# Linear recurrence moved from a stage of its own into the first feed-forward layer of a fused kernel (8 cores)

## The chip, the cores and the metric

One Trainium2 chip, 8 cores, each running the same program on its own batch element (2048 tokens of 1024 channels). The metric is the device time in microseconds of the slowest core. Three runs of the kernel before gave 2253.14, 2260.35 and 2260.65 us, median 2260.35. Nothing crosses cores, so one core's trace tells the whole program.

## The reference, cut to what matters

```python
xn = _layernorm(x)
s = recurrent(xn)        # branch 1
g = _silu(two_layers(xn))  # branch 2
x = x + s * g
# branch 1, per head of 64 channels (16 heads), after projections r, k, v, g and a decay d:
def step(S, inp):
    kv = k_t[..., :, None] * v_t[..., None, :]
    y = einsum('bhi,bhij->bhj', r_t, S + u * kv)
    return (d_t[..., None] * S + kv, y)
yn = groupnorm(y) * ln_w + ln_b
s = (yn * silu(g)) @ Wo
# branch 2, twice (l = 0, 1):
x = x + local_attention(shift_token(x)) @ wo      # window 512, 8 heads
h = layernorm(shift_token(x)) @ w1 + b1           # 1024 -> 2 * 2730
a, g = split(h);  x = x + (a * gelu(g)) @ w2 + b2  # 2730 -> 1024
```

The two branches depend only on xn until the last line: the recurrence can be computed at any time between its projections and the end.

## The kernel before, in words

Every engine runs a list of instructions written out by hand, in order, and waits on semaphores; no planner is involved. An instruction that waits holds back everything behind it on its engine. SP (SyncE) and POOL also issue the DMAs, in the same order-bound way. The stages, one after the other on every engine (`tensor_program`, `vector_program`, ... at the end of the file):

- P0: layer norm of x, turned to channels-on-partitions (`xn`).
- P1 (`pe_p1`, matmuls of L787 and L811): r, k, v, gate and decay of the recurrence, in four tiles of 512 tokens. The products kk, rq, v and gate go to DRAM (`kk_d`, `rq_d`, `v_d`, `g2x_d`), stored by SP. POOL centres the values (L657) into two buffers, each free again when SP's store of it has landed. In the last tile SP issues the first loads of P2 (`sync_p2_first`) ahead of the last stores of `v_d` and `g2x_d`.
- P2 (`pe_p2`, `dve_p2`, `act_p2`, `pool_p2`, `sync_p2`): the recurrence over 16 chunks of 128 tokens. A chunk takes on TensorE 8 transposes of kk (L973), 16 score matmuls with 64 rows (L981; even and odd heads alternate, so neighbours sit on different halves of the rows), 16 state updates (L994), 32 output matmuls of 64 columns (L1008, L1010) and 8 transposes of the result (L1022): 80 in all. VectorE masks scores, updates the state, sums, normalises and gates; ScalarE copies, squares and takes Ln and Exp of the variance; POOL makes `dvv` (L1162) and applies ln_w and ln_b (L1168, L1170). Buffers are double or triple. During P2, POOL's loads of the attention weights (`pool_prefetch`: wqkv L1241, 3 MB) run.
- Then for l = 0, 1: attention (`pe_attn`: first the front of window 0, L1294 and L1298, then 16 steps), and the feed-forward. `w1_order` writes down its first part: 22 inner tiles p of 128 channels by four token tiles t, each unit (p, t) 16 matmuls into two PSUM banks (L1849), a Gelu on ScalarE (L1860) and one operation on VectorE (L1867); its first units are mixed with the end of attention and the layer norm. A unit may start when the unit two before it is through VectorE. Then `pe_w2`: 16 blocks b (two halves of 11 inner tiles by 8 output tiles) by four t, each unit 11 matmuls into one of four banks (L1979) and one operation on VectorE. All 22 inner tiles (`h4`) are kept. w1 has a ring of four loads, w2 of six in the same memory, issued by POOL.
- P6: the second half of w2 of layer 1, the gate, `Wo` and the output.

## Time and profile before

| what | us |
|---|---|
| median of 3 runs | 2260.35 (2253.14 to 2260.65) |
| the profiled execution | 2256.41 |
| its span on the slowest core (core 7) | 2254.9 |
| spans of the 8 cores | 2240.1 to 2254.9 |
| mean granted TensorE clock | 0.924 to 0.929 of full speed |
| TensorE busy | 1903.8 (84%) |
| VectorE busy | 1186.8 (53%) |
| ScalarE busy | 841.5 (37%) |
| POOL busy | 381.7 (17%) |

Rows give an operation by engine and source line; "PEld" is TensorE's weight load, "SPq" a DMA issue of SP. A clock of 1.00 is 2.4 GHz and 0.50 is 1.2 GHz. A matmul's own duration is its latency; as matmuls overlap, the distance between two starts is what one costs.

### The profile page before, as it was taken

The numbers are of one execution on the slowest core, as the hardware profiler recorded it, in microseconds if no ns is written. First come the engines' busy times: TensorE is split into PE (matmuls) and PEld (weight loads), VectorE is DVE, ScalarE is ACT, GpSimd is POOL, SyncE is SP. The second block draws the span as 40 slices with busy tenths as digits, with TensorE's granted clock in tenths as the row PEclk, the third lists the DMA queues.
The fourth block names the chain that finished last, engine by engine and source line by source line (L and its number), as shares of the span: only waits on it lengthen the run. The fifth ranks groups of instructions, "written<-read, shape, count | busy, mean of one in ns | idle before, by whom it ended". The sixth has DMA issues, their size and how long they took to land.

```text
span 2254.9 us, 31423 instructions; the slowest of 8 cores (2240.1 to 2254.9 us)
## 1 busy us (share of the span) xinstructions
PE 1903.8 (84%) x10176; PEld 867.3 (38%) x10176; DVE 1186.8 (53%) x1813; ACT 841.5 (37%) x1546; POOL 381.7 (17%) x397
## 2 busy tenths in 40 slices
PE   2689898943458998679999999889958899999998
PEld 1233333323433443224444444334423344444444
DVE  6687887747987663652222223676554322222455
ACT  5233242323447888322112102488853111120122
POOL 1001101035760004530000000000254200001000
PEclk9799999975568999889999999999988999999999
DMA  9611011265521001004222225100100222224344
GB/s 217 109 43 52 34 54 41 88 134 118 145 66 29 11 1 29 10 1 66 38 38 35 44 35 94 29 11 1 29 1 10 47 38 38 38 35 78 94 159 159
DMA packets 93166, 129.38 MB, mean 57 GB/s; under 512 B 41712, under 2 KB 59248, under 8 KB 93008
## 3 DMA queue, kind: packets, MB, share of 16 engines
q0 software_dynamic: 28784, 71.02, 17.9%
q1 hardware_dynamic: 64224, 56.35, 8.3%
q8 instruction: 88, 1.44, 0.3%
q14 instruction: 70, 0.57, 0.1%
HBM read 156.41 MB, written 29.36 MB: 82 GB/s over the span
## 4 chain that ended last, share of the span: by engine, by line
PE 66%; DVE 11%; issue 9%; ACT 6%; DMA 3%; POOL 3%; SPq 1%; DVEq 0%; ACTq 0%; POOLq 0%
PE ps L1849 25%; PE pw L1979 10%; PE pw L787 4%; PE ps L2037 3%; PE pw L1298 3%; PE pw L811 3%; PE pw L1350 2%; PE pw L2061 2%; PE ps L1331 2%; DMA arena<-v_d 2%; DVE arena L546 2%; PE pw L1294 2%; DVE arena L1578 2%; PE ps L1336 2%; POOL arena L1824 2%
## 5 line engine op out<-in xcount | busy, mean ns | idle before, releaser
L1849 PE MATMUL ps<-arena 128*128 128x512 bf16 x2816 | 620.0, 382 | 33.1 <-DVE arena L1867 33.1
L1849 PEld LDWEIGHTS ps<-arena 128*128 128x128 bf16 x2816 | 275.2, 98 | 377.4 <-issue 48.2
L1867 DVE SCALAR_TENSOR_TENSOR arena<-ps,arena 128x512 bf16<-128x512 f32 x176 | 131.6, 750 | 464.7 <-ACT arena L1860 464.7
L1860 ACT ACTIVATE arena<-ps,arena 128x512 bf16<-128x512 f32 x176 | 120.9, 687 | 521.7 <-PE ps L1849 521.6
L1979 PE MATMUL pw<-arena 128*128 128x512 bf16 x1056 | 228.2, 379 | 0.0
L1474 ACT ACTIVATE arena<-ps,arena 128x512 bf16<-128x512 f32 (+1 forms) x448 | 203.6, 525 | 13.7 <-PE ps L1336 11.7
L1979 PEld LDWEIGHTS pw<-arena 128*128 128x128 bf16 x1056 | 103.3, 98 | 124.6
L811 PE MATMUL pw<-arena 128*128 128x512 bf16 x512 | 129.0, 402 | 7.6 <-ACT arena L723 6.4
L1836 POOL DMA_DIRECT2D arena<-w1p x44 | 23.5, 536 | 652.2 <-PE ps L1849 416.7
L1298 PE MATMUL pw<-arena 128*128 128x512 bf16 x512 | 127.1, 393 | 1.2 <-DVE arena L1995 1.2
L787 PE MATMUL pw<-arena 128*128 128x512 bf16 x512 | 125.5, 402 | 0.0
L546 DVE SCALAR_TENSOR_TENSOR arena<-ps,arena 128x512 bf16<-128x512 f32 x160 | 113.4, 741 | 20.9 <-PE ps L759 20.9
L1578 DVE TENSOR_TENSOR arena<-arena 32x512 bf16<-32x512 bf16 x256 | 110.7, 432 | 5.5 <-DVE arena L1588 0.5
L1350 PE MATMUL pw<-arena 128*128 128x512 bf16 x448 | 73.3, 305 | 45.2 <-DVE arena L1620 42.7
L1992 DVE TENSOR_TENSOR arena<-arena,pw 128x512 f32<-128x512 f32 x64 | 44.1, 689 | 106.1 <-PE pw L1979 106.1
L1824 POOL TENSOR_SCALAR arena<-arena 128x512 bf16<-128x512 f32 x64 | 81.2, 1277 | 109.8 <-DVE arena L1815 109.8
L1331 PE MATMUL ps<-arena 64*128 64x512 bf16 (+1 forms) x448 | 83.9, 310 | 11.9 <-ACT arena L1474 9.5
L759 PE MATMUL ps<-arena 32*128 32x512 bf16 x160 | 52.8, 412 | 44.7 <-DVE arena L546 40.3
L1620 DVE TENSOR_TENSOR arena<-pw,arena 64x512 bf16<-64x512 f32 x64 | 44.1, 688 | 81.1 <-ACT arena L1489 78.6
L2074 ACT ACTIVATE arena<-arena 128x512 f32<-128x512 f32 x32 | 20.2, 630 | 165.5 <-DVE arena L2091 165.5
L2037 PE MATMUL ps<-arena 128*128 128x512 bf16 x352 | 77.9, 379 | 0.0
L811 PEld LDWEIGHTS pw<-arena 128*128 128x128 bf16 x512 | 48.3, 102 | 75.2 <-issue 30.8
(178 smaller groups left out, 2629.8 us busy)
## 6 DMA issues: line engine op xcount, KB each, us to landing
arena<-w1p POOLq DMA_DIRECT2D x44, 512.0 KB, 5.2
arena<-w2p POOLq DMA_DIRECT2D x32, 352.0 KB, 5.7
arena<-x POOLq DMA_DIRECT2D x16, 512.0 KB, 4.0
out<-arena SPq DMA_DIRECT2D x16, 512.0 KB, 2.7
arena<-x SPq DMA_DIRECT2D x3, 2048.0 KB, 23.5
arena<-wqkv POOLq DMA_DIRECT2D x2, 3072.0 KB, 25.2
kk_d<-arena SPq DMA_DIRECT2D x32, 128.0 KB, 2.5
rq_d<-arena SPq DMA_DIRECT2D x32, 128.0 KB, 2.5
```

What stands on the lines that cost most here:

```text
L546: e.e.scalar_tensor_tensor(m.zb[q % 2][:, (ct % 4) * TS:(ct % 4 + 1) * TS], m.pb[n % 2], m.vecs[MIX[f]][:, ct:ct + 1], m.xx[:, ct * TS:(ct ...
L787: i = t.matmul(m.pb[4 + bank_at(u, 2 * ct + j)], m.W["w_" + nm][:, k * C + ct * 128:k * C + ct * 128 + 128], m.oper[OPER[nm]][:, k * TS:(k ...
L811: i = t.matmul(m.pb[4 + bank_at(u, 16 + j)], m.oper[nm][:, k * TS + ts_ * 128:k * TS + ts_ * 128 + 128], m.W["w_" + nm][:, k * C + nh * 51 ...
L1298: i = t.matmul(bank, m.lay[l].wq[:, o:o + 128], m.xn_at(k, w * 512, 512, sh), start=(k == 0), stop=(k == 7))
L1331: t.matmul(m.pb[S_BANK + 2 * (j % 2) + hh][:, 0:n], kf[r0:r0 + 64, ic * 512 + (kt % 4) * 128:ic * 512 + (kt % 4 + 1) * 128], m.lay[l].aq[r ...
L1474: e.e.activation(m.lay[l].at[g % 2][hh][:, o:o + n], m.pb[S_BANK + 2 * (j % 2) + hh][:, 0:n], AF.Exp, scale=m.lay[l].rk8[:, c:c + 1]).then ...
L1578: i = e.e.tensor_tensor(m.lay[l].t2[r:r + 32, :], x[x0:x0 + 32, :], m.lay[l].rope[w % 2][x0:x0 + 32, 1024 * j + 512:1024 * j + 1024], ALU. ...
L1824: e.e.tensor_scalar(m.xn_at(ct, t * 512, 512), y.scr[i % 3], y.lngv[:, ct:ct + 1], y.lnbv[:, ct:ct + 1], ALU.mult, ALU.add).then_inc(s("g_ ...
L1849: i = e.e.matmul(m.pb[2 * (n % 2) + a], y.w1[p % 4][:, k * 256 + a * 128:k * 256 + a * 128 + 128], m.xn_at(k, t * 512, 512), start=(k == 0 ...
L1867: e.e.scalar_tensor_tensor(y.h4[p][:, t * 512:(t + 1) * 512], m.pb[2 * (n % 2)], y.b1v[:, 2 * p:2 * p + 1], y.ggb[n % 2], ALU.add, ALU.mul ...
L1979: i = t.matmul(m.pb[4 + n % 4], m.lay[l].w2[r][:, k * 128:(k + 1) * 128], m.lay[l].h4[11 * half + k][:, tt4 * 512:(tt4 + 1) * 512], start= ...
L2037: i = t.matmul(m.ps[2 + co % 2], m.w2h[:, co * 1408 + k * 128:co * 1408 + (k + 1) * 128], m.lay[1].h4[11 + k][:, tt4 * 512:(tt4 + 1) * 512 ...
```

## The change: what it does

P2 is no stage any more. After P1 all engines go straight on to the attention of layer 0. The recurrence is cut into six stages a chunk, and one stage follows each unit of layer 0's feed-forward, from the unit w1 (0, 2) on: `pe_rec`, `act_rec`, `dve_rec` and `pool_rec` are called after unit n with q = n - REC_FROM, and chunk and stage are the quotient and remainder of q by 6. The result of chunk c is turned two chunks later, so the last of 108 stages lies in chunk place 17. From REC_FROM there are 144 units (36 of w1, 32 of w2, 44 of w1, 32 of w2).

To make room, `h4` of layer 0 has 11 tiles instead of 22: w1 for tiles 0 to 10, w2 of the first half, w1 for tiles 11 to 21 into the same memory, w2 of the second half. w2 of layer 0 uses PSUM banks 0 to 3 like w1, and the recurrence has banks 4 to 7. Its buffers become mostly single; `dvec` and `e3` go to DRAM and come back; the power -0.5 of the variance is taken on POOL (two small operations) instead of Ln and Exp on ScalarE; the scores of one group of four heads, all even or all odd, follow each other. SP issues no load of the recurrence in P1. SP's loads of the recurrence start when layer 0's last layer norm is through (`g_z1` 32). wqkv of layer 0 is loaded in eight pieces from inside P1's last tile, at POOL's 27th of 32 value operations, and attention starts when all eight have landed.

The last inner tile has 42 real channels of 128. Both layers now make its a and gate parts in one matmul group of 8 instead of two (`pe_w1_tail`), with a 64-row copy more on VectorE; in w2's second half of layer 0 its 11th matmul is done for two token tiles at once on the two halves of the rows.

```diff
--- before.py
+++ after.py
+        y.h4 = [m.b(T) for _ in range(11)] * 2
+        rec0 = m.off
...
+        self.absb = m.b(2 * C)
+        self.dvv = m.f(C)
+        self.sq2 = self.dvv
+        self.ysb = m.f(C)
...
+        if n == 8 * NT - 6:
+            pool_prefetch(e, m, s)
...
-        if u + 1 == NT:
-            sync_p2_first(e, m, s)
...
+    e.wait_ge(s("p1_oper"), 10 * NT)
+    pool_rope(e, m, s, 0, 0)
+    e.wait_ge(s("p1_rku"), 8 * NT)
+    e.wait_ge(s("p1_dm"), 8 * NT)
+    for b in range(2):
+        e.wait_ge(s(f"p1_krst{b}"), 32 * 4 * NT)
+    pool_wq(e, m, s, 0)
...
+T_BANK, A_BANKS, Y_BANKS = 4, (5, 6, 7, 5), (6, 7)
+STAGES = 6
...
+    sy = e.e
+    e.wait_ge(s("g_z1"), 32)
+    e.wait_ge(s("g_stm"), 64)
+    e.wait_ge(s("a_om"), 32)
+    sy.dma_start(out=m.dvr, in_=m.d["dvec_d"]).then_inc(s("p2_small"), 16)
+    sy.dma_start(out=m.e3r, in_=m.d["e3_d"]).then_inc(s("p2_small"), 16)
+    wait_p1_stored(e, s)
+    sync_chunk(e, m, s, 0)
+    sync_chunk(e, m, s, 1)
+    sy.dma_start(out=m.lnw_rep, in_=m.d["lnw_rep"]).then_inc(s("p2_small"), 16)
+    sy.dma_start(out=m.lnb_rep, in_=m.d["lnb_rep"]).then_inc(s("p2_small"), 16)
+    sync_gate(e, m, s, 0)
+    for c in range(NC + 2):
+        if c >= 2:
+            sync_yt(e, m, s, c - 2)
+        if 1 <= c < NC:
+            sync_gate(e, m, s, c)
+        if c + 2 < NC:
+            sync_chunk(e, m, s, c + 2)
...
+    if a == 0:
+        e.wait_ge(s("p2_yt"), c - 2)
+    elif a == 3:
+        e.wait_ge(s("p2_msk"), 4 * c + 1)
+    else:
+        e.wait_ge(s("p2_ysb"), 2 * (c - 1) + a)
+    for hh in range(4):
+        h = A_HEADS[a][hh]
+        ct, r0 = h // 2, 64 * (h % 2)
+        i = t.matmul(m.pb[A_BANKS[a]][:, hh * 128:(hh + 1) * 128], KK[r0:r0 + 64, ct * 128:(ct + 1) * 128],
+                     RQ[r0:r0 + 64, ct * 128:(ct + 1) * 128], start=True, stop=True)
+    i.then_inc(s("p2_am"), 1)
...
+def pe_rec_out(e, m, s, c, half):
     t = e.e
-    RQ, V = m.rqc[c % 3], m.vc[c % 3]
-    y = m.pw[1]
-    e.wait_ge(s("p2_msk"), 4 * (c + 1))
+    RQ, V = m.rqc[c % 2], m.vc[c % 2]
+    y = m.pb[Y_BANKS[half]]
+    e.wait_ge(s("p2_msk"), 4 * c + 2 + 2 * half)
     e.wait_ge(s("p2_sbf"), 2 * c + 2)
-    e.wait_ge(s("p2_ysb"), c)
-    for h in range(16):
-        ct = h // 2
-        t.matmul(y[:, h * 64:(h + 1) * 64], m.absb[c % 2][:, h * 128:(h + 1) * 128], V[:, h * 64:(h + 1) * 64],
-                 start=True, stop=False)
-        i = t.matmul(y[:, h * 64:(h + 1) * 64], RQ[:, ct * 128:(ct + 1) * 128],
-                     m.Sbf[c % 2][:, h * 64:(h + 1) * 64], start=False, stop=True)
+    for h in range(8 * half, 8 * half + 8):
+        ct, o = h // 2, (h % 8) * 64
+        t.matmul(y[:, o:o + 64], m.absb[:, h * 128:(h + 1) * 128], V[:, h * 64:(h + 1) * 64], start=True, stop=False)
+        i = t.matmul(y[:, o:o + 64], RQ[:, ct * 128:(ct + 1) * 128], m.Sbf[:, h * 64:(h + 1) * 64], start=False, stop=True)
...
+def pe_rec(e, m, s, q):
+    c, st = stage(q)
+    if c < NC:
+        if st == 0:
+            pe_rec_keys(e, m, s, c)
+            pe_rec_scores(e, m, s, c, 0)
+        elif st == 1:
+            pe_rec_scores(e, m, s, c, 1)
+            pe_rec_scores(e, m, s, c, 2)
+        elif st == 2:
+            pe_rec_scores(e, m, s, c, 3)
+        elif st == 3:
+            pe_rec_update(e, m, s, c)
+        elif st == 4:
+            pe_rec_out(e, m, s, c, 0)
+        else:
+            pe_rec_out(e, m, s, c, 1)
+    if st == 4 and 2 <= c < NC + 2:
+        pe_rec_turn(e, m, s, c - 2)
...
+def act_rec(e, m, s, q):
+    c, st = stage(q)
+    if st == 0 and c < NC:
+        act_rec_state(e, m, s, c)
+    if st == 1 and c < NC:
+        act_rec_keys(e, m, s, c)
+    if st == 1 and 1 <= c < NC + 1:
+        act_rec_squares(e, m, s, c - 1)
+    if st == 5 and 2 <= c < NC + 2:
+        act_rec_turned(e, m, s, c - 2)
...
+def dve_rec(e, m, s, q):
+    c, st = stage(q)
+    if q == 0:
+        dve_rec_zeros(e, m, s)
+    if st == 0 and 1 <= c < NC + 1:
+        dve_rec_y(e, m, s, c - 1, 1)
+    if c < NC and st == 1:
+        dve_rec_mask(e, m, s, c, 0)
+    if c < NC and st == 2:
+        dve_rec_mask(e, m, s, c, 1)
+        dve_rec_mask(e, m, s, c, 2)
+    if st == 2 and 1 <= c < NC + 1:
+        dve_rec_sums(e, m, s, c - 1)
+    if c < NC and st == 3:
+        dve_rec_mask(e, m, s, c, 3)
+    if st == 3 and 1 <= c < NC + 1:
+        dve_rec_norm(e, m, s, c - 1)
+    if c < NC and st == 4:
+        dve_rec_state(e, m, s, c)
+    if st == 5 and 1 <= c < NC + 1:
+        dve_rec_gated(e, m, s, c - 1)
+    if c < NC and st == 5:
+        dve_rec_y(e, m, s, c, 0)
...
+    if st == 3 and 1 <= c < NC + 1:
+        e.wait_ge(s("p2_red"), c)
+        gp.tensor_scalar(m.st2, m.st2, 1.0 / 64, GN_EPS, ALU.mult, ALU.add).then_inc(s("p2_rs"), 1)
+        e.wait_ge(s("p2_rs"), 2 * c - 1)
+        e.wait_ge(s("consts_v"), CONSTS_V)
+        gp.tensor_tensor(m.st2, m.st2, m.cc[-0.5].broadcast_to([128, 16]), ALU.pow).then_inc(s("p2_rs"), 1)
+    if st == 3 and c < NC:
+        wait_chunk_loaded(e, s, c)
+        e.wait_ge(s("p2_red"), c)
+        gp.tensor_tensor(heads16(m.dvv), heads16(m.vc[c % 2]),
+                         m.dvr[:, c * 16:(c + 1) * 16].unsqueeze(2).broadcast_to([128, 16, 64]),
+                         ALU.mult).then_inc(s("p2_dv"), 1)
+    if st == 4 and 1 <= c < NC + 1:
+        e.wait_ge(s("p2_nrm"), c)
+        gp.tensor_tensor(m.ysb, m.ysb, m.lnw_rep, ALU.mult).then_inc(s("p2_aff"), 1)
+        e.wait_ge(s("p2_aff"), 2 * c - 1)
+        gp.tensor_tensor(m.ysb, m.ysb, m.lnb_rep, ALU.add).then_inc(s("p2_aff"), 1)
...
+def units(l):
+    out = list(W1_ORDER)
+    if l == 0:
+        at = W1_STEP[11, 0] - 88
+        out = out[:at] + [("w2", b, t) for b in range(8) for t in range(4)] + out[at:]
+        out += [("w2", b, t) for b in range(8, 16) for t in range(4)]
+    return out
+UNITS = units(0)
+REC_FROM = next(n for n, x in enumerate(UNITS) if x == ("w1", 0, 2))
...
+def pe_w1_tail(e, m, s, l, t):
+    y = m.lay[l]
+    p, n = TAIL, 88 * l + W1_STEP[TAIL, t]
+    e.wait_ge(s(f"g_w1{p % 4}"), 16 * (W1_LOADS[p % 4] * l + p // 4 + 1))
+    e.wait_ge(s("g_z1"), 8 * (4 * l + t + 1))
+    e.wait_ge(s("g_h4"), n - 1)
+    e.wait_ge(s("g_gg"), n - 1)
+    for k in range(8):
+        i = e.e.matmul(m.pb[2 * (n % 2)], y.w1[p % 4][:, k * 128:k * 128 + 128], m.xn_at(k, t * 512, 512),
+                       start=(k == 0), stop=(k == 7))
+    i.then_inc(s("g_w1m"), 2)
...
+    if l == 0 and p >= 11:
+        e.wait_ge(s("g_w2m"), 28 + t + 1)
+    if p == TAIL:
+        h = y.h4[p][:, t * 512:(t + 1) * 512]
+        e.e.scalar_tensor_tensor(h[0:64, :], m.pb[2 * (n % 2)][0:64, :], y.b1v[0:64, 2 * p:2 * p + 1],
+                                 y.ggb[n % 2][0:64, :], ALU.add, ALU.mult).then_inc(s("g_tail"), 1)
+        e.wait_ge(s("g_tail"), 4 * l + t + 1)
+        e.e.tensor_copy(h[64:128, :], h[0:64, :]).then_inc(s("g_h4"), 1)
+        return
...
+        if l == 0 and n >= REC_FROM:
+            pe_rec(e, m, s, n - REC_FROM)
...
+    e.wait_ge(s("g_z1"), 32)
+    e.wait_ge(s("g_stm"), 64)
+    e.wait_ge(s("a_om"), 32)
+    e.e.dma_start(out=m.maskR, in_=m.d["maskA"]).then_inc(s("p2_mask"), 16)
+    e.wait_ge(s("p2_small"), 64)
+    for n, x in enumerate(UNITS):
+        if n >= REC_FROM:
+            pool_rec(e, m, s, n - REC_FROM)
+        if x[0] == "w1" and x[2] == 3:
+            p = x[1]
+            if p + 4 <= 10 or 11 <= p <= 17:
+                pool_w1(e, m, s, 0, p + 4)
+            for b in {7: (0,), 8: (1,), 9: (2,), 10: (3, 4, 5), 18: (8,), 19: (9, 10), 20: (11,), 21: (12, 13)}.get(p, ()):
+                pool_w2(e, m, s, 0, b)
+        elif x[0] == "w2" and x[2] == 3:
+            b = x[1]
+            for nb in {0: (6,), 1: (7,), 8: (14,), 9: (15,)}.get(b, ()):
+                pool_w2(e, m, s, 0, nb)
+            if b in (6, 7):
+                pool_w1(e, m, s, 0, b + 5)
+            if b == 7:
+                pool_w1(e, m, s, 0, 13)
+                pool_w1(e, m, s, 0, 14)
...
+def w2_slot(l, b):
+    return (b + 5) % 6 if l == 0 and b < 8 else (b - 5) % 6 if l == 0 else (b + 3) % 6
...
+    bank = 0 if l == 0 else 4
+    for k in range(10 if half else 11):
+        i = t.matmul(m.pb[bank + n % 4], m.lay[l].w2[r][:, k * 128:(k + 1) * 128],
+                     m.lay[l].h4[11 * half + k][:, tt4 * 512:(tt4 + 1) * 512], start=(k == 0), stop=(k == 10))
+    if not half:
         i.then_inc(s("g_w2m"), 1)
-def dve_w2(e, m, s, l, b):
+    elif tt4 % 2:
+        for x in range(2):
+            rows = slice(64 * x, 64 * x + 64)
+            tx = tt4 - 1 + x
+            t.matmul(m.pb[bank + (n - 1 + x) % 4], m.lay[l].w2[r][rows, 1280:1408], m.lay[l].h4[TAIL][rows, tx * 512:(tx + 1) * 512],
+                     start=False, stop=True).then_inc(s("g_w2m"), 1)
...
     pe_p1(e, m, s)
-    pe_p2(e, m, s)
     for l in range(2):
         pe_attn(e, m, s, l)
         pe_first(e, m, s, l)
-        for b in range(16 if l == 0 else 8):
-            pe_w2(e, m, s, l, b)
+    for b in range(8):
+        for tt4 in range(4):
+            pe_w2(e, m, s, 1, b, tt4)
...
```

## Rows read from the trace of the kernel before

**Rows 1.** Windows by stage: span, busy us of PE, PEld, DVE, ACT, POOL (instructions), clock, DMA.
```profile
476.00:666.00 190.00, 87.37 (x1292) 70.43 (x1293) 154.35 (x170) 77.70 (x114) 117.30 (x51) 0.60 0.55 120
666.00:952.00 286.00, 235.76 (x1337) 102.84 (x1335) 178.59 (x372) 201.82 (x421) 62.99 (x72) 0.92 0.07 14
952.00:1274.00 322.00, 305.44 (x1393) 135.88 (x1391) 86.74 (x119) 71.24 (x103) 32.52 (x39) 0.97 0.22 36
1274.00:1426.00 152.00, 151.85 (x704) 68.64 (x702) 46.08 (x64) 20.25 (x32) 8.74 (x15) 1.00 0.36 57
```

**Rows 2.** The chain of waits in order of time: start, us, what.
```profile
485.57 35.41 DMA arena<-v_d
...
951.60 3.47 PE ps L1849 x16
...
1001.30 272.60 PE ps L1849 x1248
1273.91 151.96 PE pw L1979 x704
...
1708.75 3.48 PE ps L1849 x16
```

**Rows 3.** Timeline of P1's end: start, us, engine, line, [idle before <- releaser].
```profile
444.67 0.23 POOL L654 TENSOR_SCALAR arena<-arena 128x8 f32<-128x8 f32 x1 [0.36 <-DVE arena L592]
...
459.50 1.04 POOL L657 TENSOR_TENSOR arena<-arena 128x512 bf16<-128x512 f32 x1 [11.14 <-DMA v_d<-arena]
...
461.38 13.39 PE L811 MATMUL pw<-arena 128*128 128x512 bf16 x48 [6.38 <-ACT arena L723]
```

**Rows 4.** DMA issues by tensor: KB each, median us from issue to landing; one long issue.
```profile
arena<-w1p POOLq DMA_DIRECT2D x44, 512.0 KB, 5.2
...
arena<-wqkv POOLq DMA_DIRECT2D x2, 3072.0 KB, 25.2
...
485.57 18.18 SPq L934 DMA_DIRECT2D arena<-v_d  x1
```

**Rows 5.** Timeline of PE: front and first scores of layer 1's attention.
```profile
1427.03 3.62 PE L1298 MATMUL pw<-arena 128*128 128x512 bf16 x16 [1.18 <-DVE arena L1995]
...
1455.59 0.39 PE L1331 MATMUL ps<-arena 64*128 64x512 bf16 x2
```

**Rows 6.** Timeline of the small matmuls, at low clock and at full clock.
```profile
590.11 0.24 PE L1008 MATMUL pw<-arena 128*128 128x64 bf16 x1
590.16 0.24 PE L1010 MATMUL pw<-arena 128*128 128x64 bf16 x1
...
610.56 0.20 PE L1008 MATMUL pw<-arena 128*128 128x64 bf16 x1
...
610.89 0.19 PE L1010 MATMUL pw<-arena 128*128 128x64 bf16 x1
...
2233.19 0.61 PE L2054 MATMUL ps<-arena 128*128 128x128 bf16 x8 [2.94 <-DVE arena L2102]
2233.64 3.62 PE L2061 MATMUL pw<-arena 128*128 128x512 bf16 x16
```

**Rows 7.** Timeline where the feed-forward of layer 0 becomes dense.
```profile
1000.07 1.82 POOL L1824 TENSOR_SCALAR arena<-arena 128x512 bf16<-128x512 f32 x2 [0.71 <-DVE arena L1815]
...
1001.30 8.99 PE L1849 MATMUL ps<-arena 128*128 128x512 bf16 x29 [10.01 <-DVE arena L1867]
1007.64 0.69 ACT L1860 ACTIVATE arena<-ps,arena 128x512 bf16<-128x512 f32 x1 [15.51 <-PE ps L1849]
```

**Rows 8.** Groups by line: count, busy us, mean ns, idle before.
```profile
L1867 DVE SCALAR_TENSOR_TENSOR arena<-ps,arena 128x512 bf16<-128x512 f32 x176 | 131.6, 750 | 464.7 <-ACT arena L1860 464.7
...
L1170 POOL TENSOR_TENSOR arena<-arena 128x1024 f32<-128x1024 f32 x16 | 48.7, 3046 | 2.3
...
L1168 POOL TENSOR_TENSOR arena<-arena 128x1024 f32<-128x1024 f32 x16 | 39.9, 2492 | 67.4 <-DVE arena L1117 67.4
...
L654 POOL TENSOR_SCALAR arena<-arena 128x8 f32<-128x8 f32 x32 | 7.4, 232 | 364.8 <-DVE arena L592 364.6
```

647 lines of the change are left out of this document (303 added, 344 removed).

## The prediction

> **What bounds the kernel now.** I read the windows by stage first, then the chain of waits in order of time, then the timelines where stages meet. The windows [rows 1] show two kinds of stage. In the feed-forward of layer 0 TensorE is busy 305 of 322 us and then 152 of 152, at clock 0.97 and 1.00, while VectorE is busy a quarter of the time, ScalarE a fifth and POOL a tenth. In P2, from 476 to 666 us, TensorE is busy 87 of 190 us at clock 0.60, VectorE 154, POOL 117, ScalarE 78: P2 is a chain between engines, with VectorE fullest. The reader is to see that the first stage has just the idle VectorE, ScalarE and POOL time that the second needs. The chain of waits [rows 2] says the same: two unbroken pieces of TensorE, 272.6 us of w1 (1248 matmuls, 0.218 us each) and 152.0 us of w2 (704, 0.216 each), and in P2 a wait of 35.4 us for a load of v_d. So the time should be about the time outside P2, plus what TensorE needs for the recurrence inside the dense stage, plus what the new seams cost.
>
> **The change part by part.** All is summed against the profiled execution, 2256.41 us with a span of 2254.9 (the 1.5 us around it stay).
>
> 1. End of P1. Before, POOL stood 11.1 us for a store of v_d behind the loads that SP had issued, TensorE 6.4 us behind that, and its next 48 matmuls took 13.4 us instead of 48 x 0.216 = 10.4 [rows 3]. Those loads are gone. TensorE's last matmul of P1, at 461.4 + 13.4 = 474.8, could come 9.4 us earlier, at 465.4. New on POOL is the prefetch ahead of its 27th value operation, that is at 444.7 [rows 3]: one rope load and eight pieces of wqkv. Behind these nine issues wait POOL's last six value operations, ScalarE's copies of the values two further on, and, four banks on, TensorE; nine issues at the 0.5 to 1 us of such an instruction are 5 to 9 us, and the slack is about 7. I take P1's end at 468, between 465 and 478.
>
> 2. wqkv is on the path now. Before, it loaded under P2 and its landing cost nothing; now attention waits for all of it. One issue of 3072 KB took 25.2 us [rows 4]. Last issued near 450 and preceded by 512 KB of rope, it would land at about 470 to 476, with 2 MB of SP's stores of v_d and g2x_d running beside it. That the two kinds of queue hinder each other is seen in the SP issue that took 18.2 us while wqkv was in flight [rows 4]; so the bound above is 474 + 18 = 492, and below it is P1's end, 466. I take 474, as the stores are a few MB and their own data the same in both kernels. TensorE is then idle some 6 us before.
>
> 3. Attention of layer 0. Layer 1 has the same attention without a P2 around it: front at 1427.03, scores at 1455.59, first w1 at 1708.75 [rows 2, 5], in all 281.7 us. For layer 0 I add 4 us, since after an idle stretch TensorE starts at about half clock (the 3 us of part 1 for 48 matmuls [rows 3]). First w1: 474 + 281.7 + 4 = 759.7 instead of 951.6 [rows 2]: -191.9 us. Bounds: -200 (landing at 466) and -174 (at 492).
>
> 4. The recurrence on TensorE. At full clock eight 128-column transposes took 2233.64 - 2233.19 = 0.45 us, 0.056 each; 64-column matmuls came every 0.030 us (610.56 to 610.89, eleven steps) and every 0.05 at low clock [rows 6]. A chunk then costs 2 x 0.45 for transposes, 16 x 0.056 = 0.90 for scores (they no longer alternate between row halves, so they don't overlap), 32 x 0.030 = 0.96 for outputs and 16 x 0.030 = 0.48 for updates: 3.24, times 16 chunks 51.8 us. A second way: P2's 87.4 us at clock 0.60 [rows 1] are 52.4 at full clock. With 3 us for 112 changes of group I take +55. Bounds: 45, if part of the P2 figure is latency, and 104, double price, if each costs what it did at low clock.
> The Trainium skill, "TensorE: Matmul & The Clock Gate", section "Back-to-back issue gap", gives about 81 ns a matmul for a stream of weight load and 128-column matmul; the trace has 56 ns in p6's transposes [rows 6]. By the page the 512 such matmuls would add 512 x 0.025 = 13 us more and the sum would be 2128; I follow the row.
>
> 5. What hides the rest. P2 used 154/16 = 9.6 us of VectorE a chunk, 7.3 of POOL and 4.9 of ScalarE [rows 1]. Six units of w1 with their stages take TensorE 6 x 3.49 + 3.2 = 24.2 us, six of w2 6 x 2.37 + 3.2 = 17.5. VectorE has 6 x 0.75 = 4.5 of its own [rows 8] in w1, so 14.1 of 24.2; in w2 about the same of 17.5; POOL 7.3. None is the bound by busy time. What could be late is the in-order chain: sums in stage 2, power on POOL, norm in stage 3, ln_w and ln_b on POOL (2.5 + 3.0 us [rows 8]), gate in stage 5. From TensorE's end of the unit of stage 2, in w1: sums done at 4.1, power 4.9, norm 7.4 (behind the unit and a mask), POOL 12.9; VectorE comes to the gate at 3 x 4.03 + 0.7 + 0.75 = 13.5. So it doesn't wait. In w2: norm done at 5.9, POOL at 11.4, VectorE at the gate at 9.4: it waits 2, and the outputs made after it reach their bank-release about when TensorE wants the bank. Behind the waiting gate on VectorE stand the next units' additions, and TensorE has four banks for them. I take +3 over the 5 chunks in w2. The power isn't in this trace: it lies between POOL's small operation of 0.23 us and its 3.0 us on 1024 elements [rows 8]; I take 0.6, as it has 16 elements.
>
> 6. Start of the recurrence. POOL's last layer norm ends at 1001.9; the first unit before REC_FROM ended at about 1007.6, slowly, after a 10 us idle of TensorE [rows 7]. SP's loads begin at 1001.9 and need some 6 us; VectorE's clearing of the state comes behind that unit's own operation, near 1010.6. TensorE waits 3 us, and the clock rises later by 2: +5, between 2 and 12.
>
> 7. Tail tile and seams. w1 saves 8 matmuls in 4 units of each layer: 2 x 32 x 0.218 = -14.0. w2 of layer 0 saves 16 of 352: -3.5. In the tail a unit is 1.7 us while Gelu, product and copy are 2.2, and before w2's second half all 88 units must be through VectorE: +3. The ring: p = 11 is loaded when b = 6 is done, with b = 7 (4 x 2.9 = 11.6 us) to cover 5.2 us [rows 4] and up to 3 of POOL's lag: 0, and 5 if POOL is later. wqkv of layer 1 is issued after b = 9, 54 us ahead of need: 0.
>
> Sum: -191.9 + 55 + 3 + 5 - 17.5 + 3 = -143.4, so 2256.4 - 143.4 = 2113. The median of the runs is 3.9 above the profiled execution; I add half and say 2115.
>
> **The rivals.**
>
> Late VectorE and POOL. If the power costs 3 us or POOL's operations slow VectorE's, the gate comes late in every chunk: about 3 us more in each of 5 chunks in w2 and 2 in 11 in w1, less the 3 counted: +34, 2149. For it: L1170 runs 3.0 where L1168, the same form, has 2.5 [rows 8]. Against: half of VectorE's time is free. In the extreme the recurrence is not hidden at all and the change doesn't do what it says; that takes 143/108 = 1.3 us more in every stage.
>
> Late wqkv. Landing at 492 to 500 instead of 474: 2133 to 2141. For it the 18.2 us issue [rows 4], against it that the rows of stores are long.
>
> Dear small matmuls: 104 instead of 52 us, 2167. Against it the full-clock rows [rows 6].
>
> Slower than before: the clock falls in the feed-forward. If TensorE pauses in each stage for VectorE or POOL, it may be granted 1.2 GHz as in P2 (0.60 [rows 1]), where it also had work between pauses. The stage has 424.6 + 55 = 480 us of dense matmuls; each us at half clock costs another. From 143/480 = 30% of it at low clock on, nothing is gained; half of it would give 2115 + 240 = 2355. Against it: the pauses of P2 were longer than its work, here about 3.5 us of w1 stand between stages of 0.5.
> The Trainium skill, "TensorE: Matmul & The Clock Gate", section "HAM oscillation — how this bites in real kernels", warns of this: bursts between idle gaps can bring the low clock back again and again. The trace agrees for P2; no row shows it in a dense stage.
>
> **How the numbers follow.** Forecast (2095 to 2135): 0.62. Late VectorE and POOL 0.11, late wqkv 0.10, dear matmuls 0.05, slower 0.07, and 0.05 for below 2095 (matmuls at 45, early landing). The time is the likeliest's, 2115. The range 2090 to 2160 holds the first three and leaves out dear matmuls, the slow clock and part of the low side. Within 0.5% (11 us, about what a measurement of this kernel can tell) of 2260 lies almost nothing: same 0.01, faster 0.92, slower 0.07.
>
> **What would show it.** Parts 1 and 2: start of the attention's front at 466 to 480, and what ended TensorE's idle time before it (the wqkv DMA or P1's gate). Part 3: first w1 near 760. Part 4: in the windows of the feed-forward, TensorE's busy time up by 50 to 60 us at clock 0.97 or more, w2's end near 1289. Part 5: idle of TensorE behind masks, gate or bank releases under 10 us in all; the power's duration. Part 6: the first stage's wait. Part 7: L1849 with 64 matmuls fewer. Wrong would be a clock under 0.9 there, a stage-by-stage idle of 1 us, or an attention that begins after 490.

## The result and the profile after

The changed kernel takes 2162.1 us (median of 5 runs), the kernel before 2260.35: ratio 0.957, 95% interval 0.955 to 0.959. The profiled execution has a span of 2158.6 us on core 7. I had said 2115, with 2090 to 2160: the gain is 98 us instead of 145, and the time lies 2 us outside the range. From here on the time of a kernel is the median of those runs alone in which no die was held at a lower clock, which is 2160.1 us for the changed kernel.

The windows by stage of the kernel after, columns as in [rows 1]. The cuts are the first w1 of layer 0, its first w2, the w1 between its two w2 halves, the second half, layer 1 up to its w2, and the end.

```profile
759.00:961.27 202.27, 174.89 (x1154) 82.69 (x1152) 111.20 (x137) 61.12 (x86) 75.75 (x53) 0.92 0.34 71
961.27:1077.58 116.31, 101.91 (x779) 50.03 (x775) 79.76 (x92) 25.79 (x31) 57.86 (x36) 0.97 0.38 82
1077.58:1245.76 168.18, 165.31 (x1071) 78.37 (x1069) 92.36 (x107) 50.27 (x69) 65.04 (x42) 0.99 0.39 77
1245.76:1323.67 77.91, 75.97 (x352) 31.54 (x353) 22.56 (x33) 19.86 (x32) 7.49 (x13) 1.00 0.50 86
1323.67:1926.68 603.01, 538.33 (x2705) 236.61 (x2705) 264.26 (x497) 273.98 (x526) 90.04 (x108) 0.95 0.14 24
1926.68:2158.60 231.92, 223.05 (x1089) 98.42 (x1087) 103.94 (x131) 36.02 (x49) 19.40 (x33) 0.99 0.41 119
```

P2 is gone as predicted. The two rows to look at are the first, where TensorE stands 27 of 202 us, and the second: 116.3 us for 32 w2 units with their stages, where part 5 has 17.5 us for six, so 93 for all, and 3 for waits: 96. The clock did not fall (0.92 to 1.00), so the rival that ended slower is out.

The second row is the same chunk over and over. Here is one in TensorE's timeline of the same core (the 4 matmuls at L1036 are scores, the 8 at L1019 transposes, the 11 at L2135 a w2 unit):

```profile
984.49 2.55 PE L2135 MATMUL ps<-arena 128*128 128x512 bf16 x11
988.10 0.38 PE L1036 MATMUL pw<-arena 64*128 64x128 bf16 x4 [1.06 <-DVE arena L1176]
989.30 0.42 PE L1036 MATMUL pw<-arena 64*128 64x128 bf16 x4 [0.81 <-DVE arena L1176]
989.65 4.14 PE L2135 MATMUL ps<-arena 128*128 128x512 bf16 x11
...
1006.50 0.61 PE L1019 MATMUL pw<-arena 128*128 128x128 bf16 x8 [0.92 <-DVE arena L1164]
1007.04 0.40 PE L1036 MATMUL pw<-arena 64*128 64x128 bf16 x4
1007.37 2.55 PE L2135 MATMUL ps<-arena 128*128 128x512 bf16 x11
```

The same unit comes round after 1007.37 - 984.49 = 22.9 us; part 5 had 17.5. About 2.8 us are waits for VectorE (its y halves, L1176, and its state multiply, L1164), and the unit behind the second wait takes 4.14 instead of 2.55 us, as its first matmuls come at the lower clock (seven of them every 0.427 us, then every 0.2165). Over the whole stretch TensorE waited 10.0 us at L1036 and 4.4 at L1019. What VectorE stood for is in its groups of that stretch (count, busy, mean ns, idle before):

```profile
L1232 POOL TENSOR_TENSOR arena<-arena 128x16 f32<-128x16 f32 x5 | 14.6, 2913 | 0.7
L1188 DVE TENSOR_TENSOR arena<-arena 128x1024 f32<-128x1024 f32 x5 | 14.2, 2849 | 11.6 <-POOL arena L1232 11.6
L1241 POOL TENSOR_TENSOR arena<-arena 128x1024 f32<-128x1024 f32 x6 | 14.1, 2351 | 6.2 <-DVE arena L1188 6.2
L1164 DVE TENSOR_TENSOR arena<-arena 128x512 f32<-128x512 f32 x6 | 10.4, 1740 | 0.6
L1195 DVE SCALAR_TENSOR_TENSOR arena<-arena 128x1024 bf16<-128x1024 f32 x6 | 7.4, 1225 | 11.1 <-POOL arena L1243 11.1
```

L1232 is the power, on 16 elements a partition: 2.91 us, where I took 0.6. L1188, the norm that waits for it, then takes 2.85 us. Behind it stand the product with ln_w and the sum with ln_b on POOL (L1241, L1243), and behind these the gate on VectorE (L1195), which waited 11.1 us.

### The profile page after: what moved, and what is told of

Its sections match the earlier page's. It is cut to its first block, busy times and chain, and to the rows that moved or that the text cites. A ratio compares the mean times of both kernels' runs of the same rounds, so it can differ in the third digit from the quotient of the medians.

```text
span 2158.6 us, 31371 instructions; the slowest of 8 cores (2140.9 to 2158.6 us)
## 1 busy us (share of the span) xinstructions
PE 1887.1 (87%) x10112; PEld 831.3 (39%) x10112; DVE 1203.4 (56%) x1839; ACT 830.0 (38%) x1514; POOL 429.3 (20%) x444
## 4 chain that ended last, share of the span: by engine, by line
PE 67%; DVE 11%; issue 8%; ACT 6%; POOL 5%; DMA 2%; DVEq 0%; SPq 0%; ACTq 0%; POOLq 0%
PE ps L1945 25%; PE pw L829 4%; PE ps L2135 4%; PE ps L2199 4%; PE pw L1369 4%; PE pw L2135 4%; PE pw L1421 3%; PE pw L2223 3%; PE pw L853 3%; PE ps L1402 3%; DVE arena L586 2%; PE pw L1365 2%; POOL arena L1898 2%; PE ps L1407 2%; DVE arena L1643 1%
## 5 line engine op out<-in xcount | busy, mean ns | idle before, releaser
L1945 PE MATMUL ps<-arena 128*128 128x512 bf16 x2688 | 605.8, 384 | 23.1 <-DVE arena L1976 23.1
L1945 PEld LDWEIGHTS ps<-arena 128*128 128x128 bf16 x2688 | 258.8, 98 | 342.1 <-issue 41.4
L1976 DVE SCALAR_TENSOR_TENSOR arena<-ps,arena 128x512 bf16<-128x512 f32 x168 | 125.3, 748 | 344.8 <-ACT arena L1960 344.8
L1960 ACT ACTIVATE arena<-ps,arena 128x512 bf16<-128x512 f32 x168 | 115.5, 688 | 497.5 <-PE ps L1945 497.4
L1542 ACT ACTIVATE arena<-ps,arena 128x512 bf16<-128x512 f32 (+1 forms) x448 | 204.0, 526 | 14.4 <-PE ps L1407 12.5
L2135 PE MATMUL ps<-arena 128*128 128x512 bf16 x672 | 156.3, 385 | 2.2 <-DVE arena L1974 2.2
L853 PE MATMUL pw<-arena 128*128 128x512 bf16 x512 | 128.2, 400 | 9.9 <-DVE arena L624 8.5
L1369 PE MATMUL pw<-arena 128*128 128x512 bf16 x512 | 126.7, 392 | 3.4 <-ACT arena L2165 1.9
L829 PE MATMUL pw<-arena 128*128 128x512 bf16 x512 | 125.6, 402 | 0.0
L586 DVE SCALAR_TENSOR_TENSOR arena<-ps,arena 128x512 bf16<-128x512 f32 x160 | 113.2, 739 | 20.8 <-PE ps L801 20.8
L1421 PE MATMUL pw<-arena 128*128 128x512 bf16 x448 | 74.4, 308 | 45.1 <-DVE arena L1685 42.6
L2135 PEld LDWEIGHTS ps<-arena 128*128 128x128 bf16 x672 | 62.8, 99 | 78.0 <-issue 9.6
L2236 ACT ACTIVATE arena<-arena 128x512 f32<-128x512 f32 x32 | 20.2, 631 | 171.9 <-DVE arena L2253 171.9
L2199 PE MATMUL ps<-arena 128*128 128x512 bf16 (+1 forms) x352 | 83.4, 380 | 0.0
L696 POOL TENSOR_SCALAR arena<-arena 128x8 f32<-128x8 f32 x32 | 7.4, 232 | 363.9 <-DVE arena L632 363.5
L853 PEld LDWEIGHTS pw<-arena 128*128 128x128 bf16 x512 | 47.9, 101 | 77.0 <-issue 32.3
```

Of the source, the lines that this page charges most:

```text
L586: e.e.scalar_tensor_tensor(m.zb[q % 2][:, (ct % 4) * TS:(ct % 4 + 1) * TS], m.pb[n % 2], m.vecs[MIX[f]][:, ct:ct + 1], m.xx[:, ct * TS:(ct ...
L829: i = t.matmul(m.pb[4 + bank_at(u, 2 * ct + j)], m.W["w_" + nm][:, k * C + ct * 128:k * C + ct * 128 + 128], m.oper[OPER[nm]][:, k * TS:(k ...
L853: i = t.matmul(m.pb[4 + bank_at(u, 16 + j)], m.oper[nm][:, k * TS + ts_ * 128:k * TS + ts_ * 128 + 128], m.W["w_" + nm][:, k * C + nh * 51 ...
L1369: i = t.matmul(bank, m.lay[l].wq[k][:, o:o + 128], m.xn_at(k, w * 512, 512, sh), start=(k == 0), stop=(k == 7))
L1421: i = t.matmul(m.pb[O_BANK][:, tq0:tq0 + n], m.lay[l].vt[(w if kt >= 4 else w - 1) % 3][:, c:c + 128], m.lay[l].at[g % 2][hh][:, o:o + n], ...
L1542: e.e.activation(m.lay[l].at[g % 2][hh][:, o:o + n], m.pb[S_BANK + 2 * (j % 2) + hh][:, 0:n], AF.Exp, scale=m.lay[l].rk8[:, c:c + 1]).then ...
```

## Experiments

Ten kernels, each an edit of the changed one (the last three combine edits). "First w2 stretch" is from the first w2 unit to the next w1 unit, and so on; on eight cores the changed kernel has 114.9 to 117.9 us for it. One figure is that of the profiled core, from which the others differ by at most 0.3; two are the least and the most of the cores.

| run | us | ratio, 95% interval | first w2 stretch, us |
|---|---|---|---|
| changed kernel | 2160.1 | 0.957 (0.955 to 0.959) | 114.9 to 117.9 |
| e1 no power | 2141.7, one run | none | 99.3 |
| e2 every second unit | 2147.1 | 0.950 (0.947 to 0.953) | 85.4 |
| e3 late start | 2158.8 | 0.956 (0.952 to 0.961) | 116.6 to 116.8 (cores 0 to 3) |
| e4 full rows | 2154.9 | 0.953 (0.950 to 0.957) | 114.6 to 116.6 |
| e5 power on ScalarE | 2142.4 | 0.948 (0.946 to 0.950) | 96.4 |
| e6 product late | 2163.2 | 0.958 (0.956 to 0.959) | 115.7 to 120.7 |
| e7 weights late | 2172.5 | 0.962 (0.960 to 0.964) | 114.5 to 117.9 |
| e8 all | 2128.7 | 0.943 (0.941 to 0.945) | 89.0 |
| e9 power and rows | 2138.4 | 0.947 (0.943 to 0.951) | 96.4 |
| e10 all, late start | 2128.6 | 0.944 (0.943 to 0.946) | 89.1 |

**e1, the power left out.**

```diff
-        gp.tensor_tensor(m.st2, m.st2, m.cc[-0.5].broadcast_to([128, 16]), ALU.pow).then_inc(s("p2_rs"), 1)
+        gp.tensor_scalar(m.st2, m.st2, 1.0, GN_EPS, ALU.mult, ALU.add).then_inc(s("p2_rs"), 1)
```

> Left out: the power -0.5 of the recurrence's variances (128 x 16); a cheap multiply-add of the same shape on POOL stands in its place, with the same semaphores, so the values are scaled wrongly and nothing else changes. Theory A (the chain sums, power, norm, ln_w, ln_b, gate sets a chunk's period between the w2 units of layer 0's first half, and the power's 2.9 us is in it once a chunk): about 5.3 chunks stand there, so the stretch from the first w2 unit to the next w1 unit falls from 116 us to 101-104, and the kernel by 12 to 16 us, to 2146-2150. Theory B (the units' own load on VectorE and the slots' width set the period; the power only moves a wait): the stretch stays over 112 and the kernel within 4 us. In both the w1 stretches stay, as a chunk there takes 24 us and the chain is under 21.

The stretch fell by 17 us, a little more than theory A had, and the kernel by 18, to 2141.7, in a single run. The stretch's window and two groups on core 7:

```profile
949.00:1048.30 99.30, 97.23 (x780) 49.36 (x776) 77.61 (x91) 25.82 (x31) 40.92 (x33) 1.00 0.45 96
...
L1188 DVE TENSOR_TENSOR arena<-arena 128x1024 f32<-128x1024 f32 x5 | 13.4, 2675 | 0.0
...
L1232 POOL TENSOR_SCALAR arena<-arena 128x16 f32<-128x16 f32 x5 | 1.0, 203 | 0.8 <-POOL arena L1229 0.8
```

The stand-in takes 0.20 us for 2.91, TensorE's clock is 1.00 in the stretch for 0.97, and VectorE's idle time ahead of the norm is 0, for 11.6. VectorE's busy time hardly changed (77.6 for 79.8 us), so its load was not what set the period: theory B falls. The 17 us are the power and what hung on it, the clock in the units behind the waits included. The norm is still at 2.68 us, since POOL's product now runs beside it from the start.

**e2, a stage after every second w2 unit.**

```diff
+REC_AT = {}
+for n, x in enumerate(UNITS):
+    if n >= REC_FROM and (x[0] != "w2" or (x[2] % 2 == 1 if x[1] < 8 else x[2] != 1)):
+        REC_AT[n] = len(REC_AT)
...
-        if l == 0 and n >= REC_FROM:
-            pe_rec(e, m, s, n - REC_FROM)
+        if l == 0 and n in REC_AT:
+            pe_rec(e, m, s, REC_AT[n])
```

Two added waits on ScalarE's last copies keep the order where stages now stand among w2 units.

> The recurrence's stages stand after every second w2 unit of the first half of layer 0's feed-forward (16 stages there instead of 32) and after three of four in the second half; the w1 stretches keep one a unit. Theory A (chain length against slot width): a chunk's 6 stages then take 12 units = 28 us there, more than the chain's 23, so the waits are gone and the stretch is 32 units x 2.37 + 16 stages x 0.6 = 86 us, for 116: -30. The 16 stages come back at the end, beside w2 units of 2.37: 22 stages instead of 6 there, each 0.6, and some wait, as a chunk takes 8 units = 19 us plus stages 3.6 = 22.6 there, about the chain's length: +10 to +15. Net -15 to -20, so 2142-2147. Rival B (the small matmuls themselves and the low granted clock behind them make the extra time, not the waits): the stretch falls only by its 16 stages, to about 100, and the end gets it back: net -5 to 0.

The first stretch took 85.4 us, 86 expected, without a wait: 75.8 for the units and 0.60 for each of 16 stages, where part 4 has 0.57 (55 us for 96). Rival B's 100 did not come. The total, -13, is a little short of the expected -15 to -20, and the loss came in another place: the second w2 stretch grew by 3.4 us only, the w1 stretch between them from 166.5 on six of the eight cores (168.2 on the others, core 7 among them) to 182.9. That stretch now has 44 full stages; before it had 28, and 12 of the last chunks that are nearly empty on TensorE. So of the 16.4 us some 10 are 16 stages more, and 6 a longer wait at its end. The timeline ahead of that wait, VectorE and POOL, core 7:

```profile
1213.15 1.89 POOL L1237 TENSOR_TENSOR arena<-arena 128x1024 f32<-128x1024 bf16 x1
1213.27 2.86 DVE L1189 TENSOR_TENSOR arena<-arena 128x1024 f32<-128x1024 f32 x1 [1.78 <-POOL arena L1233]
...
1216.27 2.34 POOL L1242 TENSOR_TENSOR arena<-arena 128x1024 f32<-128x1024 f32 x1 [1.23 <-DVE arena L1189]
1216.88 1.87 DVE L1981 COPY arena<-arena 64x512 bf16<-64x512 bf16 x1
...
1222.40 0.29 DVE L1981 COPY arena<-arena 64x512 bf16<-64x512 bf16 x1
```

The last w1 tile has four units of 8 matmuls, 1.7 us each. Here they carry stages, VectorE falls behind them, and the second w2 half waits for its last copy 8.4 us (2.2 in the changed kernel). The rows also show the copy of the tail tile, 0.29 us alone, at 1.87 when POOL's ln_w (L1242) runs: it ends at 1218.75, when POOL's instruction, from 1216.27 for 2.34, has ended.

**e3, a late start.**

```diff
-REC_FROM = next(n for n, x in enumerate(UNITS) if x == ("w1", 0, 2))
+REC_FROM = next(n for n, x in enumerate(UNITS) if x == ("w1", 1, 3))
```

> The recurrence begins five units later, after w1 tile 1 of the last quarter of time instead of after w1 tile 0 of the third. Theory A (TensorE stands 20.8 us at 796-817 because chunk 0's operands are asked for only after the layer norm's last rows and land 6 us later, while w1 work that needs none of them stands behind): TensorE's idle there falls from 20.8 to under 10 us, what is left being the layer norm itself; five stages more stand beside w2 units of the second half: +3 to +6. Net -6 to -12, so 2150-2156. Rival B (the idle is the layer norm's own on VectorE and POOL, which all w1 units behind need, and the recurrence only happens to stand there): idle unchanged, net +3 to +6 from the end.

In the changed kernel's timeline the start is this (core 7):

```profile
808.30 1.82 POOL L1898 TENSOR_SCALAR arena<-arena 128x512 bf16<-128x512 f32 x2 [1.31 <-DVE arena L1889]
...
812.49 0.75 SPq L994 DMA_DIRECT2D arena<-v_d  x1
...
816.82 1.01 PE L1019 MATMUL pw<-arena 128*128 128x128 bf16 x8 [20.82 <-DMA arena<-v_d]
```

In the late start, on core 1:

```profile
804.79 16.56 PE L1945 MATMUL ps<-arena 128*128 128x512 bf16 x64 [10.09 <-DVE arena L1976]
824.81 1.01 PE L1019 MATMUL pw<-arena 128*128 128x128 bf16 x8 [3.45 <-DVE arena L1142]
```

Both theories held in part. Of the 20.8 us, 10.1 are the layer norm's own and stay; the kernel before had 10.01 there [rows 7]. The recurrence added 10.7, of which the late start left 3.5, VectorE's clearing of the state. The first w1 stretch fell by 7 us, and the one between the w2 halves takes 169.2, 1 to 3 more. The total moved by 1.3 us, less than the 6 to 12 expected and less than its interval, so the runs do not tell it from nothing.

**e4, full rows.**

```diff
-    for k in range(10 if half else 11):
+    for k in range(11):
...
-        rows = slice(0, 64) if k == 10 else slice(0, 128)
+        rows = slice(0, 128)
```

> The 64-row last matmul of each w2 accumulation is made with all 128 rows again, weights of the upper half zero: in the second half of layer 0's w2 (one full 11th matmul for each of 32 units instead of two 64-row ones for a pair) and in the last stage of layer 1. Theory A (a switch of row grouping exposes a weight load, about 0.1 us each, which eats the half rows' saving): layer 0's second half stays within 1.5 us, the last stage falls from 155.8 to 148-150, so the kernel falls by 5 to 8 us, to 2154-2157. Rival B (as predicted: the two halves run beside each other and save 0.22 us a pair; the longer last stage has another cause, such as the output stores or VectorE): +3.5 in layer 0's second half, 0 in the last stage: 2165-2166.

Two blocks of layer 1's last stage, timeline of TensorE: the changed kernel, then this one.

```profile
2123.05 5.22 PE L2199 MATMUL ps<-arena 128*128 128x512 bf16 x22
2128.21 0.62 PE L2216 MATMUL ps<-arena 128*128 128x128 bf16 x8
...
2135.21 0.61 PE L2216 MATMUL ps<-arena 128*128 128x128 bf16 x8 [2.93 <-DVE arena L2264]
2135.66 5.30 PE L2223 MATMUL pw<-arena 128*128 128x512 bf16 x16
```

```profile
2101.65 4.91 PE L2192 MATMUL ps<-arena 128*128 128x512 bf16 x22
2106.40 0.61 PE L2209 MATMUL ps<-arena 128*128 128x128 bf16 x8
```

From one group's start to the next's it is 5.16 us with 64-row matmuls and 4.75 without: a 64-row matmul costs 0.2 us more than the full one that it replaces. There are 32 such blocks; from layer 1's first w2 to the end it is 225.2 us instead of 231.9, so 6.7 less, and the kernel fell by 5.2. Layer 0's second half took 77.4 us on five cores and 79.1 on three, for 77.9 on seven and 79.6 on one: there the two 64-row matmuls of a pair stand together, and the changed kernel's timelines of matmuls and of weight loads show why nothing is saved.

```profile
1250.17 0.39 PE L2143 MATMUL ps<-arena 64*128 64x512 bf16 x2
1250.49 4.49 PE L2135 MATMUL ps<-arena 128*128 128x512 bf16 x20
1254.91 0.39 PE L2143 MATMUL ps<-arena 64*128 64x512 bf16 x2
```

```profile
1250.16 0.10 PEld L2143 LDWEIGHTS ps<-arena 64*128 64x128 bf16 x2 [0.42 <-issue]
1250.49 1.41 PEld L2135 LDWEIGHTS ps<-arena 128*128 128x128 bf16 x8 [0.23 <-issue]
```

A pair's period is 4.74 us = 20 x 0.2165 + 0.41, and two full matmuls would be 0.43. The weight loads, hidden behind matmuls elsewhere, stand open at each change of rows: 0.09 us before the pair, 0.10 behind it. The Trainium skill, "TensorE: Matmul & The Clock Gate", section "The mechanism", says that a weight load overlaps matmuls in flight where its row group differs, and that matmuls in different row groups run together. The trace agrees with the second, as two matmuls of 0.2165 us each are followed by the next one 0.32 us after the first began; at the way back to full rows, which share the groups in use, the load is not hidden. That loads between full-row matmuls are hidden, in the same row groups, the trace shows too, by their spacing of 0.2165 us without a gap. The 5.30 us group is another thing: 16 matmuls, some of them at the lower clock, behind an idle of 2.9 us, 1.7 us more than elsewhere, and still there in e4. The kernel before has the same idle, and 3.62 us behind it [rows 6].

**e5, the power on ScalarE.**

```diff
+    if st == 3 and 1 <= c < NC + 1:
+        e.wait_ge(s("p2_red"), c)
+        e.e.activation(m.st2, m.st2, AF.Ln, scale=1.0 / 64, bias=m.cc[GN_EPS]).then_inc(s("p2_rs"), 1)
+        e.wait_ge(s("p2_rs"), 2 * c - 1)
+        e.e.activation(m.st2, m.st2, AF.Exp, scale=-0.5).then_inc(s("p2_rs"), 1)
```

> The power -0.5 of the variances is made on ScalarE, as a logarithm and an exponential of 128 x 16 at the same stage, instead of POOL's multiply-add and power; POOL's product d*v then starts right after the sums. Theory A (the chain's length sets a chunk's period between w2 units): it takes the power's 2.9 us and the 0.2 us before it out and puts about 1 us of ScalarE in, if no function table has to be fetched between w2 units; the product is then nearly over when the norm starts, so the norm takes 1.2 to 2 us instead of 2.85. A period falls from 22.9 to 19 us and the stretch from 116 to about 99; in the w1 stretches ScalarE's Gelu table comes and goes once a chunk and nothing waits for it. The kernel: 2141 to 2148. Rival B (the stretch follows only the power itself, as in the run without it, and the table changes cost TensorE 1 us a chunk in the w1 stretches): 2150 to 2156.

The groups of the first w2 stretch, core 7:

```profile
L1193 DVE TENSOR_TENSOR arena<-arena 128x1024 f32<-128x1024 f32 x5 | 9.3, 1856 | 0.9 <-ACT arena L1135 0.9
L1133 ACT ACTIVATE arena<-arena 128x16 f32<-128x16 f32 x5 | 1.5, 309 | 20.3 <-DVE arena L1187 20.3
L1133 ACT ACT_TABLE_LOAD x1 | 1.3, 1283 | 5.8 <-DVE arena L1187 5.8
L1135 ACT ACTIVATE arena<-arena 128x16 f32<-128x16 f32 x5 | 1.1, 216 | 0.5
```

The power is now 0.53 us, the norm 1.86, and TensorE waits 0.2 us in the whole stretch. The stretch takes 96.4 us on every core: 75.8 for the units and 0.64 a stage. That it meets the 96 of part 5 is in part luck, as part 5 had 3 us of waits in it and 0.54 a stage. The total fell by 18 us, as much as without a power. The two table loads a chunk in the w1 stretches (1.28 us each) cost TensorE nothing: 166.5 us there, as the changed kernel has on most cores. Theory A stands, rival B falls.

**e6, the product d*v late.** The three lines of L1236 move behind L1243, so behind ln_w and ln_b.

> POOL's product d*v stands behind the affine's two operations instead of ahead of them. Theory A (a VectorE operation with two operands in SBUF runs at half speed while POOL works on its own): the norm then has POOL idle beside it and takes 1.23 us in every chunk for a mean of 2.75 now; the affine starts 1.6 us earlier, and the chain is shorter by that; but the product now stands between the gate and the first half of y, where it costs 0 to 1.9 us, and the gate or the state multiply beside it is slowed. The w2 stretch falls by 0 to 8 us: 2152 to 2160. Rival B (the norm is slow by its shape and its operands alone): its mean stays at 2.7, and the stretch grows by the product's 1.9 us a chunk: 2165 to 2172.

```profile
L1195 DVE SCALAR_TENSOR_TENSOR arena<-arena 128x1024 bf16<-128x1024 f32 x6 | 16.2, 2699 | 9.7 <-POOL arena L1237 9.7
...
L1241 POOL TENSOR_TENSOR arena<-arena 128x1024 f32<-128x1024 bf16 x6 | 11.4, 1899 | 0.0
...
L1188 DVE TENSOR_TENSOR arena<-arena 128x1024 f32<-128x1024 f32 x5 | 6.1, 1225 | 11.4 <-POOL arena L1232 11.4
```

The norm, with POOL idle beside it, takes 1.225 us, and the gate, which now has the product beside it, 2.70 instead of 1.225. So POOL's work beside it is what slows the norm, as theory A has it, and not its shape, as rival B has it; the total lies between the two, as the stall only moved to the gate, and the kernel gained nothing (3 us more, within the intervals). The Trainium skill, "SBUF — State Buffer", section "Who interferes with whom", says that a VectorE instruction with two SBUF inputs contends with a GpSimd instruction that reads SBUF, and that the later one blocks until the first is done. The rows agree: in e2's timeline a norm that began 0.1 us after the product of 1.89 took 2.86, so 1.6 more than alone. Half speed for the 1.8 us that the two share, which theory A supposed, would have cost 0.9. VectorE's additions with one operand in PSUM (L2155, 0.68 us) were not touched.

**e7, the attention weights late.** The call of the prefetch moves from six v items ahead of P1's end to behind it.

> POOL's issue of layer 0's attention weights and rotation tables stands behind its last v item again instead of six items ahead. Theory A (as predicted: the landing of 8 weight pieces in some 16 us would stand on the path, and the early issue hides all but 1.5 us of it): the front starts 12 to 18 us later and the kernel takes 2172 to 2180. Rival B (the front waits for POOL's last v and g items or their stores in any case, so the weights would land beside them): the front starts within 4 us of now, 2160 to 2166.

TensorE's and POOL's timelines on core 3, and the changed kernel's on core 7:

```profile
452.46 1.04 POOL L697 TENSOR_TENSOR arena<-arena 128x512 bf16<-128x512 f32 x1
...
485.03 6.07 PE L1367 MATMUL pw<-arena 128*128 128x512 bf16 x16 [20.90 <-DMA arena<-wqkv]
```

```profile
459.26 1.04 POOL L699 TENSOR_TENSOR arena<-arena 128x512 bf16<-128x512 f32 x1 [7.03 <-DMA v_d<-arena]
...
463.51 8.91 PE L853 MATMUL pw<-arena 128*128 128x512 bf16 x32 [8.51 <-DVE arena L624]
473.87 3.62 PE L1369 MATMUL pw<-arena 128*128 128x512 bf16 x16 [1.45 <-DMA arena<-wqkv]
```

On average over the cores the front starts 12 us later (481.0 for 469.2), and the kernel is 12 us slower: theory A. P1 itself ends 9 us sooner without the prefetch in front of its last items (459.8 for 468.4), so the early issue buys 21 us of landing for 9 of P1. Those 9 are not the issuing, which is 5.1 us on POOL in both kernels: with the weights in flight POOL waits 7.0 us for a store of v_d (the first row of the second timeline), and with them behind it does not wait (the first row of the first). A 256 KB store of v_d took 8.4 us from issue to landing in the changed kernel, as the median of four on core 7, and 2.0 us in e7 on the same core.

**e8, all together.** The edits of e4 and e5, and stages after two of three w2 units of the first half, none in the last w1 tile. Against e2:

```diff
-    if n >= REC_FROM and (x[0] != "w2" or (x[2] % 2 == 1 if x[1] < 8 else x[2] != 1)):
+    if n >= REC_FROM and x[:2] != ("w1", 21) and (x[0] != "w2" or ((4 * x[1] + x[2]) % 3 != 2 if x[1] < 8 else x[2] != 1)):
```

> Together: the power on ScalarE; the recurrence's stages after two of three w2 units in the first half of layer 0's feed-forward, after none of the last w1 tile's four short units, and after three of four w2 units of the second half; full rows in the 11th matmul of each w2 accumulation. Theory A (each cause holds by itself and they do not overlap beyond the w2 stretch): the first w2 stretch takes 32 x 2.37 + 21 x 0.6 = 88 to 90 us for 116, the w1 stretch behind it 168 + 11 x 0.6 = 175 less the 6 us stand at its end that the run with every second unit had, so 172 to 176, the second w2 stretch 80, the two last stages 7 us less: -27 + 6 + 2 - 7 = -26, so 2130 to 2138. Rival B (the stages moved to the end meet the last loads or the chain again): the second stretch takes over 88 and the gain stays at -15: 2143 to 2150.

```profile
963.20:1052.30 89.10, 89.10 (x634) 43.43 (x632) 59.38 (x74) 20.55 (x29) 23.49 (x17) 1.00 0.41 86
1052.30:1224.20 171.90, 169.03 (x1193) 81.84 (x1192) 99.39 (x122) 75.59 (x102) 54.76 (x37) 1.00 0.42 83
1224.20:1302.50 78.30, 76.98 (x369) 35.25 (x368) 27.54 (x36) 23.93 (x37) 12.20 (x15) 1.00 0.53 92
```

In the windows of its slowest core TensorE is never idle in the first w2 stretch. The rows are core 4's. The 2128.7 us are 5.7% under the kernel before and 31 us under the changed one, a little under theory A's range of 2130 to 2138; the three stretches came out within 2 us of its count.

**e9, power and rows; e10, all with the late start.** e9 is e4 and e5 together; e10 is e8 with the start of e3, and with stages after five of six w2 units of the second half instead of three of four, so that all find a place.

> The power on ScalarE and full rows in every 11th w2 matmul, with the recurrence's stages left after every unit as in the changed kernel. If the two causes add (17 us and 7 us as measured alone), the kernel takes 2135 to 2139. The run with the stages moved as well took 2128.7, and its stretches showed only 2 to 3 us for the moving: theory A, the rest of its gain was the full rows and short stretches at the lower clock, so this run comes within 4 us of it, 2128 to 2133. Theory B, the moving itself is worth the remaining 6 to 8 us, by less for VectorE and POOL to do beside the w2 units: 2135 to 2139.

The causes add: 2138.4, inside theory B's range and outside theory A's, with both stretches as in e5 and e4. The number is theory B's, but not its cause shown. Against e8 the stretches differ by 3 us (96.4 + 166.5 + 79.1 against 89.0 + 171.9 + 78.3), the totals by 10, and the two intervals overlap. Where the rest lies can be read in the two profiled executions, as a mean over the eight cores: attention begins at 474.5 us in e9 and 470.1 in e8, ahead of everything in which the two differ, and from there to the end it is 1656.3 and 1650.8. So of the 9.9 us between the mean spans 4.4 come before the moved stages can act, 2.8 are the stretches, and 2.7 lie in layer 1, whose matmuls are the same in both.

> The version with the power on ScalarE, the stages moved and the full rows, with the recurrence begun five units later as well. Theory A (the late start is worth the 7 us of TensorE's idle that it took away when made alone, less what the last stages cost beside the end's w2 units): 2121 to 2126. Rival B (as in the run with the late start alone, where only 2 to 4 us of the 7 came through to the end, the last five stages now stand in the second half's w2 units and delay layer 1's weights, which are fetched only when the recurrence is done): 2127 to 2135, with an idle for layer 1's weights ahead of its front.

Rival B. The first w1 stretch fell by 7 us, the later ones grew by 3 + 3, and the total is e8's. Layer 1's weights were not waited for, so the idle it names did not come; the loss is the stages, and 3.8 us in which the second w2 half waited for VectorE at the end of w1, for 2.2 in e8.

## Why the prediction was wrong

The step that failed is part 5: the chain from the sums to the gate was priced with 0.6 us for the power, which took 2.91, and so with 3 us of waits in the w2 stretch; it took 116.3 us instead of 96, with 14.4 us of waits and 5.5 of lower clock behind them. Parts 6 and 7 and layer 1's front missed 23 more. By its parts, on core 7, whose execution took 2160.1 us, 47 over the 2113 of the sum:

- **Part 1 wrong, part 2 right, and their sum right by luck.** The front began at 473.87, 474 predicted. But P1 ended at 472.4 instead of 468, and the idle for wqkv was 1.45 us instead of 6; on the other cores it was 1.2 at most, and on three of them VectorE ended it. Of the 6.8 us that P1's end was to gain this core got 2.4, and the mean of the cores, 469.8 before, went to 468.4. SP's loads are gone, but POOL still waited 7.0 us for a store of v_d, now beside the loads of wqkv, and TensorE 8.5 us behind VectorE; e7, without these loads there, has P1's end at 459.8 in the mean. That run also shows wqkv's landing as the path if it is late.
- **Part 3 right.** First w1 at 759.05, predicted 759.7.
- **Part 4 right, some 10% low.** Six w1 units with their stages take 24.4 us (24.2 predicted), and a stage costs 0.60 to 0.64 us (e2, e5) where 55 us for 96 make 0.57. The rival of dear small matmuls is out.
- **Part 5 wrong, 20 us.** The term that was mis-sized is the power: "I take 0.6, as it has 16 elements", and it took 2.91. I had its upper bound at 3.0 and put that into a rival of chance 0.11, with 3 us a chunk in w2 for it, without working it through the chain as I had done with 0.6. The chain from sums to gate was the right mechanism and even the right place. By my own times the gate came 2 us late with a power of 0.6; with 2.9, and a norm held up 1.6 us by POOL's product, it came some 6 us late by the same count, and the period went from 17.5 to 22.9: in the w2 stretch 14.4 us of waits and, by difference, 5.5 of lower clock. e1, with the power alone left out, takes 17 us of it away, and e5 all 20. The rival had the right cause and too little of it, 3 us a chunk in w2 where it was 5.4; its 2 us a chunk in w1 did not come, as a chunk's 24.4 us there cover the chain.
- **Part 6 wrong, 6 us.** I took TensorE's piece at 1001.30 for the unit just before the recurrence's start. It was a unit two tiles later; the recurrence stands nine w1 units in, ahead of the layer norm's end, so that its first stage holds up units that had been running beside it. 10.7 us instead of 5 (e3).
- **Part 7 wrong, 12 us.** The w1 saving came (-6 in layer 1). The half rows of w2 saved nothing in layer 0, where I counted -3.5, and cost 6.7 in layer 1, a term that the sum does not have: the change gives the last stage a 64-row matmul too (e4). 1.7 us more are one group at the lower clock.
- **Layer 1's front, 5 us, not caused.** It took 256.5 us from front to the first early w1 on core 7, 251.6 before. But the eight cores of one execution lie at 252 to 258 after and at 251.4 to 255.1 before, with the slower ones showing pieces like the first line here (cores 7 and 5 of the changed kernel, 16 matmuls each):

```profile
1323.67 5.30 PE L1369 MATMUL pw<-arena 128*128 128x512 bf16 x16 [1.94 <-ACT arena L2165]
...
1310.89 3.62 PE L1369 MATMUL pw<-arena 128*128 128x512 bf16 x16 [1.94 <-ACT arena L2165]
```

The same idle of 1.94 us ahead, and the clock falls on one core and not on the other. So the comparison of one core with itself, before and after, overstates this term by some 3 us. The rest, about 2 us, is scattered, and its cause stays open.

These make 43 of the 47 us. The other 4 lie in layer 0's feed-forward: the dearer stages, and one piece at the lower clock in the w1 stretch between the w2 halves (168.2 us on core 7, 166.5 on six of the eight cores). The range's end of 2160 held the power's price alone, not together with parts 6 and 7; that the time came out only just beyond it is no merit of the sum.

## What to carry to other kernels

An operation that the trace does not show, and that stands in an in-order chain between engines, is priced at both ends before the period of the chain is compared with the time that covers it; the size of its operand was no guide here, as two operations on the same 128 x 16 took 0.20 and 2.91 us. Where the cover shrinks, here from 24 to 17.5 us a chunk, the chain counts again, and moving one operation to an idle engine (18 us, e5) was worth more than spreading the stages (13 us, e2). And a matmul on half the rows is to be counted with the changes of rows on its two sides, 0.1 us each here: alone it lost 0.2 us, and a pair gained nothing.

## What the hardware showed that I had not expected

- POOL's power of 128 x 16 took 2.91 us, a multiply-add of the same shape 0.20; ScalarE's logarithm and exponential 0.31 and 0.22, plus 1.28 for a table when Gelu stands between.
- Three VectorE instructions between SBUF operands waited out a POOL instruction beside them: norm 1.23 to 2.85 us, gate 1.23 to 2.70, a copy 0.29 to 1.87. Reordering POOL's work moved the stall to the next such instruction (e6).
- A single 64-row matmul among full ones cost 0.2 us more than a full one.
- With 3 MB of loads in flight a 256 KB store took 8.4 us to land, and 2.0 without them (e7).
- Pauses of about 1 us for TensorE could bring a unit at 4.14 instead of 2.55 us; idles of equal length did so on one core and not on another.
